# Cross-attention's first weights and input taken in before the stage begins, no weight copies in device memory, expert weights loaded in cross-attention's last batches

**Trace summary.** How to read it: one execution, slowest core, us unless ns; L and a number is a source line. 1 busy time by engine, 2 the same in 40 slices (tenths; PEclk the granted TensorE clock), 3 DMA queues, 4 the chain that set the end, 5 groups by cost and what they waited for, 6 DMA issues and landing times. The chain is left out here.

```text
span 2591.8 us, 45802 instructions
## 1 busy us (share of the span) xinstructions
PE 2437.1 (94%) x14878; PEld 2217.2 (86%) x14878; DVE 1693.9 (65%) x4785; ACT 1301.5 (50%) x3308; POOL 1176.3 (45%) x1571
## 2 busy tenths in 40 slices
PE   4899999689999999999999989999999999999598
PEld 4888888579998999999998979999999999898476
DVE  5677777475756666575656666675757566766676
ACT  4676677354545445454545455454545454544311
POOL 3577677243434334343433334343435343444354
PEclk8999999899999999999999999999999999999799
DMA  7444445321211211121122111111111111110543
GB/s 245 148 161 158 141 160 184 133 87 43 63 52 48 61 49 53 52 63 52 38 89 71 61 61 57 42 52 52 59 40 59 53 42 56 52 45 18 206 136 123
DMA packets 102532, 218.18 MB, mean 84 GB/s; under 512 B 20176, under 2 KB 50608, under 8 KB 102048
## 3 DMA queue, kind: packets, MB, share of 16 engines
q1 hardware_dynamic: 96512, 186.78, 22.5%
q0 software_dynamic: 5600, 18.41, 2.1%
q10 hardware_dynamic: 224, 10.49, 1.2%
HBM read 150.32 MB, written 75.81 MB: 87 GB/s over the span
## 5 line engine op out<-in xcount | busy, mean ns | idle before, releaser
L1296 POOL TENSOR_SCALAR x_probs<-x_probs,x_inv 112x376 f32<-112x376 f32 x512 | 633.4, 1247 | 190.5 <-DVE x_inv L1501 190.5
L1290 POOL TENSOR_SCALAR x_bias<-x_top 112x1 f32<-112x1 f32 x512 | 123.4, 241 | 915.9 <-DVE x_top L1473 915.6
L1354 ACT ACTIVATE x_probs<-x_probs,x_bias 112x376 f32<-112x376 f32 x512 | 308.4, 603 | 421.0 <-POOL x_bias L1290 421.0
L1611 PE MATMUL x_ps_f<-x_xT,x_wq 128*128 128x448 f32 x1536 | 342.7, 373 | 7.1 <-DVE x_wq L1406 4.4
L1625 PE MATMUL x_ps_r<-x_wo,x_oT 128*128 128x512 f32 x1344 | 343.6, 391 | 1.4 <-DVE x_wo L1406 1.4
L1572 PEld LDWEIGHTS x_ps_o<-x_pT,x_v 128*128 128x128 f32 (+1 forms) x2304 | 294.5, 191 | 36.2 <-DVE x_pT L1480 18.3
L1572 PE MATMUL x_ps_f<-ctxT,x_wk 128*128 128x376 f32 x1536 | 307.4, 336 | 10.6 <-DVE x_wk L1406 8.3
L1572 PE MATMUL x_ps_s<-x_kT,x_qT 128*112 128x376 f32 x1536 | 312.6, 339 | 4.2 <-DVE x_top L1473 4.2
L1611 PEld LDWEIGHTS x_ps_f<-x_xT,x_wq 128*128 128x128 f32 x1536 | 282.0, 189 | 37.2 <-DVE x_v L1451 8.8
L1572 PE MATMUL x_ps_o<-x_pT,x_v 128*128 128x224 f32 (+1 forms) x2304 | 299.4, 274 | 12.9 <-DVE x_pT L1480 12.9
L1572 PE MATMUL x_ps_f<-x_wv,ctxT 128*128 128x512 f32 (+1 forms) x1152 | 305.4, 402 | 4.8 <-DVE x_kT L1451 4.8
(11 more groups left out here) (207 smaller groups left out, 3923.0 us busy)
## 6 DMA issues: line engine op xcount, KB each, us to landing
ctxT<-ctxs SPq DMA_DIRECT2D x62, 752.0 KB, 4.4
ctxs<-ctxT SPq DMA_DIRECT2D x32, 752.0 KB, 5.1
x_xT<-h2T SPq DMA_DIRECT2D x16, 896.0 KB, 4.9
room<-in_ctx_dram SPq DMA_DIRECT2D x32, 256.0 KB
m_wn<-in_L_ffn_W_dram SPq DMA_DIRECT2D x32, 256.0 KB
x2r<-sums SPq DMA_DIRECT2D x28, 257.5 KB, 3.5
w_xa<-in_x_dram SPq DMA_DIRECT2D x32, 224.0 KB, 4.4
w_xr<-in_x_dram SPq DMA_DIRECT2D x32, 224.0 KB, 4.5
```

Source lines behind the costliest of these rows:

```text
L1290: pool.tensor_scalar(bias[:, m:m + 1], top[:, m:m + 1], -0.1 * NEG, -SCALE, ALU.max, ALU.mult) \
L1296: pool.tensor_scalar(probs[0:T, m, 0:SE], probs[0:T, m, 0:SE], inv[:, m:m + 1], None, ALU.mult).then_inc(normed, 1)
L1354: act.activation(probs[0:T, m, 0:SE], probs[0:T, m, 0:SE], ACT.Exp, bias=bias[:, m:m + 1], scale=SCALE, accum_out=total[:, m:m + 1]).then_ ...
L1611: last = pe.matmul(out[:, 0:T4], wq[:, a, c, n * D:(n + 1) * D], xT[:, b_, c, :], start=c == 0 and (a, b_) == PASSES[0], stop=c == KC - 1 ...
```

**Timings so far.**

| | before |
|---|---|
| time, median of 3 runs | 2589.68 us |
| the profiled execution's own time | 2593.48 us |
| its span in the profile | 2591.8 us |
| TensorE matmuls busy | 2437.1 us (94%) |
| VectorE busy | 1693.9 us (65%) |
| ScalarE busy | 1301.5 us (50%) |
| GpSimd busy | 1176.3 us (45%) |
| queue of the weight copies | 10.49 MB, read and written in device memory |
| mean granted TensorE clock | 0.979 |

**Reference program.**

```python
x = x + self_attention(layernorm(x), Wq, bq, Wk, bk, Wv, bv, Wo, bo)    # windows of 64, step 32
x = x + cross_attention(layernorm(x), ctx_1024, mask, Wq, Wk, Wv, Wo)   # softmax over 375 keys
h = layernorm(x)
probs = softmax(h @ wg)
idx, gate = argmax(probs), max(probs)
x = x + gate * (W[idx] @ h + b[idx])
```

**Modification.** The copies in device memory are gone, and cross-attention reads the inputs' own weights. A space of 64 KB per partition is shared by the three functions. In self-attention's last turn, once its query, key and value weights are no longer used, cross-attention's first weights and its first input (four batches) are loaded there, in three groups; ScalarE and VectorE split them before the tail's first step and behind its first and second. In cross-attention's last four batches and behind its last value product, 31 of the 32 expert units are loaded into the same space; the last one is loaded in the experts' function. There GpSimd makes 16 low parts instead of 10, with the first three gathers put before the last three of these, and the low parts are written over the loaded units. The transposed weights lie in another order, which changes the access patterns of the products, and not their count.

```diff
+
+        def placed(name, shape, dt=F32):
+
+            ends.append(ends[-1] + 4 * math.prod(shape[1:]))
+            return nc.alloc_sbuf_tensor_at(f"w_{name}", shape, dt, offset=ends[-2])
+
+        wq = placed("wq", [P, 2, KC, C], F32R)
+        wk = placed("wk", [P, 2, KC, P], F32R)
+        wv = placed("wv", [P, 2, KC, P], F32R)
+        xa = placed("xa", [T, TB, C])
+        assert ends[-1] - space == 4 * math.prod(first["wq"].shape[1:])
+        hT = placed("hT", [P, 2, KC, TB, T], F32R)
+        stage = placed("stage", [P, 2, 1024])
+        assert ends[-1] - ends[-2] == 4 * math.prod(first["wk"].shape[1:])
+        blank = placed("blank", [P, blanks.shape[1]])
+        ends[-1] = -(-ends[-1] // 32) * 32
...
         ctx_out = [sem(f"ctx_out{n}") for n in range(2)]
+        EARLY = ["wk", "xT"] + [f"wq{c}" for c in range(KC)] + ["wv"]
+        early_in = {name: sem(f"early_{name}") for name in EARLY}
+        early_hi, early_lo = sem("early_hi"), sem("early_lo")
...
+        PARTS = {name: ((name, HI), (name, LO), (f"{name}_raw", 0)) for name in ("wq", "xT", "wk", "wv")}
+
+        def early_part(name):
+
+            Wq2, Wk2, Wv2 = next_weights
+            if name[:2] == "wq":
+                c = int(name[2:])
+                return [first[n][:, a, c, :] for n, a in PARTS["wq"]], Wq2[c * P:(c + 1) * P, 0:2 * C]
+            if name == "xT":
+                src = h2T[:, :, 0:TB * T].rearrange("c p t -> p c t")
+            else:
+                src = (Wk2 if name == "wk" else Wv2)[:, 0:C].rearrange("(c p) d -> p c d", p=P)
+            return [first[n][:, a] for n, a in PARTS[name]], src
...
+                def load_early(names):
+                    for name in names:
+                        (_, _, raw), src = early_part(name)
+                        sp.dma_start(raw, src).then_inc(early_in[name], 16)
+
                 def turn_of(turn, last=False):
                     for s, fs in enumerate(fills.lists[fills.which(turn)]):
+                        if last and s == 1:
+                            sp.wait_ge(fill_ready, fills.until(turn, ("V", 0)))
+                            sp.wait_ge(h1_ready, TB * TURNS)
+                            sp.wait_ge(w_lo, len(plan))
+                            sp.wait_ge(blank_out, 32 * (rest.shape[0] // P))
+                            for done in h2_out:
+                                sp.wait_ge(done, 16)
+                            load_early(EARLY[0:2])
+                        if last and s > 1:
+                            load_early(EARLY[2 * s - 2:2 * s] if s + 1 < TB else EARLY[4:])
...
+                def high_early(names):
+                    for name in names:
+                        (hi, _, raw), _ = early_part(name)
+                        act.wait_ge(early_in[name], 16)
+                        act.activation(hi, raw, ACT.Copy).then_inc(early_hi, 1)
+
...
-                for n, (dst, src) in enumerate(copies):
-                    act.dma_start(dst, src).then_inc(copied[n], 16)
...
                 turn_of(Turn(TURNS - 1))
+                high_early(EARLY[0:2])
                 for s, fs in enumerate(TAIL):
                     step(Turn(TURNS), s, fs, "T" if s == 0 else "")
+                    high_early(EARLY[2:4] if s == 0 else EARLY[4:] if s == 1 else [])
...
+                def low_early(names):
+                    for name in names:
+                        (hi, lo, raw), _ = early_part(name)
+                        dve.wait_ge(early_hi, EARLY.index(name) + 1)
+                        dve.tensor_tensor(lo, raw, hi.bitcast(F32), ALU.subtract).then_inc(early_lo, 1)
...
+                low_early(EARLY[0:2])
                 for s, fs in enumerate(TAIL):
                     step(Turn(TURNS), s, fs, "T" if s == 0 else "")
+                    low_early(EARLY[2:4] if s == 0 else EARLY[4:] if s == 1 else [])
...
+def cross_inputs(nc, space, C, CC, T):
+
+
+
+
+    KC = C // P
+    shapes = {"wq": [P, 2, KC, 2 * C], "xT": [P, 2, KC, 4 * T], "wk": [P, 2, CC, C], "wv": [P, 2, CC, C]}
+    tensors, at = {}, space
+    for name, shape in shapes.items():
+        tensors[name] = nc.alloc_sbuf_tensor_at(f"x_{name}", shape, F32R, offset=at)
+        at += 4 * math.prod(shape[1:])
+        low = [P, 1] + shape[2:]
+        tensors[f"{name}_raw"] = nc.alloc_sbuf_tensor_at(f"x_{name}_raw", low, F32, offset=at - 4 * math.prod(low[1:]))
+    return tensors, at
+
+
...
+                def load_experts(units):
+                    for u in units:
+                        e, o = divmod(u, KC)
+                        sp.dma_start(experts[:, u, :], W[e, o * P:(o + 1) * P, :]).then_inc(W_in[e], 16)
...
                 def load_w(piece):
                     kind, half, n = piece
-                    sp.dma_start(weight(piece)[LO].bitcast(F32), weight_source(piece)).then_inc(w_in[kind, n], 16)
+                    sp.dma_start(weight_raw(piece), weight_source(piece)).then_inc(w_in[kind, n], 16)
 
...
-                for p in FIRST_SPLITS[0]:
-                    load_w(p)
-                load_x(0)
-                for p in FIRST_SPLITS[1]:
-                    load_w(p)
                 load_mask(0)
-                for p in FIRST_SPLITS[2]:
-                    load_w(p)
                 load_mask(1)
...
+                    if b >= NB - QUAD:
+                        if b == NB - QUAD:
+                            sp.wait_ge(fill_ready, until(("Q", NB // QUAD - 1, H - 1)))
+                        n = b - NB + QUAD
+                        load_experts(range(2 * KC * n, min(2 * KC * (n + 1), UNITS_QX)))
                 store(TILE_OF[NB - 2])
                 load_base(TILE_OF[NB])
+                sp.wait_ge(fill_ready, until(("V", NB - 1, NKC - 1)))
+                load_experts(range(UNITS_QX, E * KC - 1))
...
-                for p in FIRST_SPLITS[0]:
-                    split(p)
-                for f in HEAD[0:4]:
-                    fill(f)
-                for c in range(KC):
-                    split_x(0, c)
-                    split(("q", 0, c))
-                for f in HEAD[4:8]:
-                    fill(f)
-                for p in FIRST_SPLITS[2]:
-                    split(p)
-                for f in HEAD[8:]:
+                for f in HEAD:
...
-    POOLED = 10
+    POOLED = 16
+    SOON = 3
...
-        sem = stack.enter_context(semaphores(nc, "m", kept))
-
-        wT = sb("wT", [P, 2, KC, E, C], F32R)
-        wn = sb("wn", [P, WN, C])
+        sem = stack.enter_context(semaphores(nc, "m", kept + W_in))
+
+        wT = [sb("wT_hi", [P, E, KC, KC, P], F32R), 
+              nc.alloc_sbuf_tensor_at("m_wT_lo", [P, E, KC, KC, P], F32R, offset=space)]
         bias = sb("bias", [P, E, C])
...
         with nc.Block() as block:
             @block.sync
             def _(sp):
-                for u in range(UNITS):
-                    e, o = divmod(u, KC)
-                    if u >= WN:
-                        sp.wait_ge(w_ready, u - WN + 1)
-                    sp.dma_start(wn[:, u % WN, :], W[e, o * P:(o + 1) * P, :]).then_inc(w_in[u % WN], 16)
+                sp.dma_start(experts[:, UNITS - 1, :], W[E - 1, C - P:C, :]).then_inc(W_in[E - 1], 16)
...
                 for u in range(POOLED):
+                    if u == POOLED - SOON:
+                        for n in range(2):
+                            pool.wait_ge(kept[n], 16 * len(range(n, TILES, 2)))
+                        pool.wait_ge(index_ready, 1)
+                        for k in range(SOON):
+                            gather(k)
                     pool.wait_ge(w_raw, u + 1)
                     pool.tensor_tensor(transposed(u, LO), transposed(u, LO).bitcast(F32), transposed(u, HI).bitcast(F32),
                                        ALU.subtract).then_inc(w_pooled, 1)
 
-                for n in range(2):
-                    pool.wait_ge(kept[n], 16 * len(range(n, TILES, 2)))
-                pool.wait_ge(index_ready, 1)
-                for k in range(U):
+                for k in range(SOON, U):
...
             def _(pe):
                 def transpose_w(u):
-                    pe.wait_ge(w_in[u % WN], 16 * (u // WN + 1))
+                    if u % KC == 0:
+                        pe.wait_ge(W_in[u // KC], 16 * KC)
                     if 4 <= u < POOLED + 4:
                         pe.wait_ge(w_raw, u - 3)
                     elif u >= 4:
                         pe.wait_ge(w_lo, u - POOLED - 3)
                     for c in range(KC):
-                        last = pe.transpose(ps_w[u % 4][:, c * P:(c + 1) * P], wn[:, u % WN, c * P:(c + 1) * P], ident[:])
+                        last = pe.transpose(ps_w[u % 4][:, c * P:(c + 1) * P], experts[:, u, c * P:(c + 1) * P], ident[:])
...
-                                         wT[:, b_, c, bass.ds(e, 1), :].rearrange("p a o -> p (a o)"),
+                        last = pe.matmul(ps_y[k % 2][:].rearrange("p (o k) -> p o k", o=KC), rT[:, k % 2, a, c, :],
```

(114 more changed lines are left out.)

5 lines of the change are left out of this document (removed).

**After the run.** Change in run time: -1.1%.

The changed kernel takes 2562.98 us, median of 4 runs (2561.7 to 2564.64); the kernel before, over 4 runs, 2590.43 us (2588.4 to 2595.92). The ratio is 0.9891, 95% interval 0.9879 to 0.9904. The profiled executions differ by 28.9 us of span, 2591.8 to 2562.9.

A forecast was written before the change was run, and what follows sets the result against it. The prediction took the kernel as a three-stage chain on TensorE, busy 94% of the span, with its idle time at three places counting. 2589.7 - 16 - 5 - 6 gave about 2562 us, range 2552 to 2573.

The forecast's parts named there:

- minus 16 us in the first turn: Self-attention's first turn: without the weight copies TensorE's 15.9 us context-tile wait falls to about 1 us, some speed returns.
- minus 5 at the change of stages: Between attentions: ready weights and input save 9 to 10 us, splits and loads cost 4 to 5; net minus 5 us.
- minus 6 in the experts' function: Experts: weights there and six more halves on GpSimd leave VectorE 16; low halves end about 2456, minus 6 us.
- the three places: First turn, between attentions, and experts: where the change touches idle TensorE; minus 16, minus 5 and minus 6 us.
- a wait of 1 us: First turn: TensorE's wait for a context tile expected to remain without the copies, about 1 us instead of 15.9.
- forecast 9 to 10: Cross-attention's start: with weights and input ready, K starts about 485, Q about 491 and runs through; minus 9 to 10 us.
- forecast 4 to 5: Last turn and tail: seven loads and the splits move in, partly ahead of probabilities TensorE waits for; plus 4 to 5 us.
- The reason given for the tail: Last turn and tail: loads and splits lie partly in idle time, partly ahead of probabilities TensorE waits for; plus 4 to 5 us.
- The way to the other side: Early loads delay last-turn context tiles, splits lie wholly on tail's chain (18 us), GpSimd slows VectorE's 28 operations; about 2595 us.

**Why the prediction came out right, and where it was off.**

The prediction was 2562 us, made of minus 16 us in the first turn, minus 5 at the change of stages and minus 6 in the experts' function. The kernel takes 2562.98 us, 27.5 less than before. (The terms add up to 2562.7 us, not 2562.) In the profiled executions (28.9 us apart) the terms are 17.5, 4.3 and 8.8, and 1.7 us are lost between the last two. So the range and the three places were right, with two terms too small, one a little too large, and a loss that the sum did not have.

**The main cause is the weight copies.** Cross-attention's weights, 10.5 MB, were copied within device memory in self-attention's first turn. Beside them a context tile came late, and TensorE stood for 15.9 us. With the copies left out of the old kernel, and nothing else changed, it takes 2574.41 us instead of 2589.46; with them put back into the new kernel it takes 2580.15 instead of 2562.98, and the wait is back with 15.4 us. So the copies make up 15 to 17 us of the 27.5. The forecast of minus 16 us took a wait of 1 us to remain, and that step missed: the tile had landed when TensorE came to it, and the gain up to the last turn was 17.5 us (with the copies put back, that mark comes 15.5 us later again). Some of it is speed, as forecast: between 50 and 75 us the mean granted clock was 0.65 before and is 0.97 now.

**Why the copies delayed it** was not part of the forecast beyond "behind the copies in the DMA engines". Between 43 and 70 us the copies' queue moved 6.88 MB in 169 packets, 41 KB each, and the loads' queue 0.61 MB in 526, 1.2 KB each; a 224 KB load took 22.5 us to land (4.5 us in the page's median). Between 50 and 62 us, where both had work, they moved 76 and 71 packets, 3.54 and 0.07 MB. The old kernel with its copies in pieces of at most 4 KB shows the other case: between 67 and 69 us the two queues moved 333 and 299 packets, 0.33 MB each. Packet for packet the share is the same, and the loads' bytes get through many times faster. That kernel still took 2595.19 us, for ScalarE, which issues the copies, was held at issuing them and its exponentials came 23.1 us late; whether short pieces would have spared the context tile was therefore not seen. The Trainium skill, "DMA: Bandwidth & Descriptors", section "Queues, rings and completion order", says that a DMA engine takes turns between queues packet by packet; by that rule a queue of small packets gets a small share beside one of large packets, and the traces agree, with 76 packets against 71 and 333 against 299.

**The change of stages** came out as forecast in sum and nearly in its parts: 9.0 us won at cross-attention's head, from its first instruction to its values' product (forecast 9 to 10), 4.7 lost in self-attention's tail, from the last turn's probabilities to the last transposes (forecast 4 to 5). The reason given for the tail, splits put ahead of probabilities that TensorE waits for, was right in part. In the changed kernel with its splits moved back to the head of cross-attention, the tail takes 18.87 us instead of 22.25, so the splits cost 3.4 us. Set side by side, the two tails differ in three places. The output products start 11.17 us after the probabilities instead of 9.49; this is in the main the forecast reason, splits ahead in ScalarE's and VectorE's queues, with 1.7 us. The stretch of these products is 0.5 us shorter, by the clock. And 2.2 us come at the end, from the last residual sum to the transposes, where two operations of GpSimd on one column took 1.33 and 1.72 us beside VectorE's splits, instead of 0.57 and 0.27: a cost that the forecast did not name. The other 1.4 us of the 4.7 come without any early split: the old kernel without copies also took 18.90 us and not 17.51, and its twelve output products took 4.60 us where the kernel before has 3.01. That is TensorE's clock. The splits were also larger than forecast on VectorE, 12.7 us instead of 10, because one of them took 5.53 us; on ScalarE they took 7.9 where 8 were forecast. (The seven loads are 4.06 MB in the unit of the 10.5 MB, not 3.9.)

The changed kernel with early loads and late splits needs 60.42 us over tail and head, the changed one 56.04: 4.4 us are the early splits' (the two kernels' whole times differ by about 6, of which the rest has no place in these traces). The loads alone are worth nothing against the kernel before (60.29 us) and 2.6 us against the old kernel without copies (63.06 us); the runs do not separate this from the clock.

**In the experts' function** the term was mis-sized: 6 us forecast, 8.1 measured up to the last low part, 8.6 up to the second tile's products and 8.8 over the whole function. The index of the rows came 2.8 us later, where 3 to 4 were allowed for, and the 16 low parts took 10.3 us, from 2423.43 to 2433.71, where 11 were reckoned. Direction and reason were right, that GpSimd's added work slows VectorE's 28 small operations (8.70 us instead of 4.64). In the changed kernel with GpSimd's share put back to 10 of 32 units the last low part is done 41.23 us after the function's start, against 39.85 with 16 and 47.93 in the kernel before. So 6.7 us come from the weights being there, and 1.4 from the larger share.

**What was not forecast at all** is that the lead shrinks from 21.8 us, at cross-attention's first scores, to 20.1 us at the experts' start. It first grows by 1.05 us in the first batch, then falls slowly over the whole stage, and 1.2 us goes in the last step, where nine products take 2.27 us instead of 1.45 and twelve take 4.46 instead of 3.98, with nearly the same waits before them (2.64 us and 2.78). The last is the clock. The slow fall has no place that the two traces tell apart, and its cause stays open; it is within what executions of one kernel differ by.

**The way to the other side**, about 2595 us, was three costs at once. The early loads did not hold up context tiles in the last turn: its last probabilities come at 443.06 us, and at 443.10 in the old kernel without copies, which has no such loads. The splits lay on the tail's chain with 3.4 us and not 18. And GpSimd's added subtractions slowed the first four of the 28 small operations, to 1.14 to 1.31 us each, and not all, because GpSimd stops for the index after 13 of its 16.

**What to carry to other kernels.**

A large copy within device memory is not free because no engine reads its result yet: look at the time to landing of the loads beside it and at the packets of each queue, and at the engine that issues it. Weights that the next stage needs are worth most when the work on them is done early too; in this kernel the loads alone won 1.3 us at the stage's head (35.57 us instead of 36.83), with the splits 9.0. Before shifting work to an idle engine, price what it does to its neighbour's small operations: six units moved to GpSimd returned 1.4 us.

**What the runs showed of the hardware.**

- A 65 KB packet of a copy between two places in device memory occupied one DMA engine for about 2.9 us: between 38 and 42 us 17 of them, 1.11 MB, took 77.8% of 16 engines' time. Loads in another queue got through one packet for one beside them (71 for 76, between 50 and 62 us). With the copies in short pieces 299 load packets went beside 333, in 2 us; but the issuing engine was held, and two issues took 16.00 us.
- VectorE and GpSimd hold each other up over some instructions. A subtraction of two tiles in SBUF over 128x1792 took 5.53 us on VectorE beside GpSimd's subtractions, where 128x1024 took 1.22 us undisturbed; GpSimd's operations on one column took 1.33 and 1.72 us, instead of 0.57 and 0.27, beside VectorE's splits. The Trainium skill, "SBUF — State Buffer", section "SBUF: two separate sides", describes this as an exclusive lock on a shared pair of ports, held for the whole instruction, between a GpSimd instruction and a VectorE instruction in a two-port mode or (against a GpSimd instruction that reads SBUF) with two SBUF inputs. The trace agrees: the second of the two column operations ended at 464.32 us, the split beside it at 464.27, and one of the 28 small operations of VectorE took 1.30 us beside a GpSimd subtraction of 1.26 us that began with it, where 28 of them in a row took 4.64 us without one, 0.17 us each. VectorE's low parts of expert weights, whose one input lies in PSUM, kept their 0.6 us each beside GpSimd.
- The same instructions differ by 1 to 2 us from kernel to kernel, by where half clock (1.2 instead of 2.4 GHz) falls: the tail's twelve output products took 3.01, 4.59, 4.60 and 5.11 us in four kernels, each time behind a wait of 0.64 to 0.96 us. In the changed kernel the granted clock was 0.59 of full speed between 450 and 475 us, where TensorE was busy for half the time. The window's line: stretch, its length, busy us of PE, PEld, DVE, ACT and POOL, granted clock, DMA share, GB/s.

```profile
450.00:475.00 25.00, 12.01 (x46) 10.00 (x47) 11.91 (x21) 9.01 (x12) 10.04 (x10) 0.59 0.26 89
```
